# A tenth one-hot table in the first slab of a recommendation tower, and an earlier load of the second slab's ids

**Profile.** One profiled execution on the slowest core, in us unless ns is written; L12 is line 12 of the kernel. 1 busy time (PEld: TensorE's weight loads), 2 busy tenths in 40 slices (PEclk: granted clock), 3 DMA queues, 4 the chain that ended last, 5 costly groups with the idle time before them and its releaser, 6 DMA issues.

```text
span 387.9 us, 8841 instructions
## 1 busy us (share of the span) xinstructions
PE 357.2 (92%) x3125; PEld 351.0 (91%) x3125; DVE 194.0 (50%) x519; ACT 162.1 (42%) x300; POOL 273.4 (71%) x279
## 2 busy tenths in 40 slices
PE   0676697999999999999999999999999999999987
PEld 0666697999999999999999989999999989999987
DVE  1559336674337740775257541774257540762213
ACT  3342376236423634255523634355423734234512
POOL 5777777777777777777777777777777777777000
PEclk9988699999999999999999999999999999999999
DMA  7999332523253323522253323531252123414030
GB/s 175 257 243 281 95 98 63 140 81 102 63 127 98 95 57 82 151 83 67 61 127 98 100 63 88 136 92 57 68 121 89 47 68 79 133 47 91 9 73 3
DMA packets 46283, 38.85 MB, mean 100 GB/s; under 512 B 32766, under 2 KB 39158, under 8 KB 46266
## 3 DMA queue, kind: packets, MB, share of 16 engines
q1 hardware_dynamic: 35390, 18.42, 19.3%
q0 software_dynamic: 8704, 17.84, 16.8%
q10 hardware_dynamic: 2172, 2.37, 2.5%
HBM read 33.06 MB, written 5.55 MB: 100 GB/s over the span
## 4 chain that ended last, share of the span: by engine, by line
POOL 44%; PE 26%; issue 15%; SPq 7%; DMA 6%; ACT 1%; POOLq 0%; DVE 0%; ACTq 0%
POOL rows L408 44%; PE lookup L709 10%; PE gram L744 8%; SPq L292 5%; DMA hot_ids<-ids 3%; PE lookup L725 2%; DMA pair_products<-stage 1%; PE mlp L769 1%; PE mlp L768 1%; PE mlp L770 1%; DMA inter<-pair_products 1%; DMA rows<-tbl,idx 1%; SPq L383 1%; PE lookup L768 0%; POOLq L168 0%
## 5 line engine op out<-in xcount | busy, mean ns | idle before, releaser
L408 POOL DMA_INDIRECT rows<-tbl,idx x272 | 272.7, 1002 | 84.3 <-issue 82.0
L709 PE MATMUL lookup<-hot,table_high 125*128 125x256 f32 x576 | 150.0, 298 | 17.4 <-DVE table_low L583 12.9
L578 DVE TENSOR_SCALAR hot<-hot_rows 128x512 fp32r<-128x512 f16 (+1 forms) x320 | 109.2, 409 | 102.1 <-PE lookup L709 93.4
L709 PE MATMUL lookup<-hot,table_low 125*128 125x256 f32 x576 | 146.2, 291 | 0.0
L709 PEld LDWEIGHTS lookup<-hot,table_high 125*128 125x128 f32 x576 | 115.5, 201 | 19.5 <-issue 15.6
L709 PEld LDWEIGHTS lookup<-hot,table_low 125*128 125x128 f32 x576 | 115.5, 200 | 0.0
L744 PE MATMUL gram<-emb 128*104 128x104 f32 x1024 | 96.7, 255 | 1.1 <-ACT emb L280 0.6
L744 PEld LDWEIGHTS gram<-emb 128*104 128x104 f32 x1024 | 95.4, 172 | 1.6 <-issue 1.6
L472 ACT COPY stage<-gram 104x416 f32<-104x416 f32 x128 | 64.7, 505 | 32.0 <-PE gram L744 32.0
L280 ACT COPY emb<-lookup 128x512 f32<-128x512 f32 (+1 forms) x40 | 21.7, 543 | 101.3 <-PE lookup L709 97.6
L725 PE MATMUL lookup<-ident,rows 128*128 128x128 f32 x272 | 38.9, 276 | 8.7 <-ACT emb L283 7.3
(11 more groups left out here) (81 smaller groups left out, 282.6 us busy)
## 6 DMA issues: line engine op xcount, KB each, us to landing
pair_products<-stage SPq DMA_DIRECT2D x28, 169.0 KB
rows<-tbl,idx POOLq DMA_INDIRECT x272, 2.5
raw<-tbl SPq DMA_DIRECT2D x5, 448.0 KB
hot_ids<-ids SPq DMA_DIRECT2D x8, 256.0 KB, 3.3
raw<-tbl ACTq DMA_DIRECT2D x4, 448.0 KB
inter<-pair_products SPq DMA_DIRECT2D x15, 117.0 KB
hot_ids<-ids SPq DMA_DIRECT2D x8, 192.0 KB, 3.2
hot_ids<-ids SPq DMA_DIRECT2D x8, 128.0 KB, 3.2
```

Source lines behind the costliest of these rows:

```text
L408: nc.gpsimd.indirect_dma_start(rows[h][:, n * EMBED:(n + 1) * EMBED], None, tables[f], bass.IndirectOffsetOnAxis(idx[:, tile, f:f + 1], ax ...
L578: nc.vector.tensor_scalar(hot[:, k, 0:n, :], hot_rows[:, first:first + n, :], float(k), None, ALU.is_equal).then_inc(hot_made, 1)
L709: last = nc.tensor.matmul(lookup[fill % LOOKUP_BANKS][:, n * SLAB:(n + 1) * SLAB], part[t][:, k * EMBED:(k + 1) * EMBED], hot[0:ROW_PARTS, ...
```

**Timings so far.**

| what | value |
|---|---|
| median of 3 runs | 389.98 us (389.89 to 390.4) |
| profiled execution, its own time | 389.67 us |
| its span in the trace | 387.9 us |
| granted TensorE clock, mean | 0.982 |
| busy: PE, POOL, DVE, ACT | 357.2, 273.4, 194.0, 162.1 us |
| chain that ended last | POOL 44%, PE 26%, issue 15%, SP queue 7%, DMA 6% |

**Task.**

```python
e = jnp.stack([tbl_0[ids[:, 0]], ..., tbl_25[ids[:, 25]]], axis=1)
combined = jnp.concatenate([dense[:, None, :], e], axis=1)            # 2048 x 27 x 128
inter = jnp.einsum('bfd,bgd->bfg', combined, combined)
flat = inter[:, iu, ju]                                               # 351 pairs above the diagonal
h = jnp.concatenate([dense, flat, dense], axis=1)
h = jnp.maximum(h @ W_top1 + b_top1, 0.0)                             # 607 -> 512
h = jnp.maximum(h @ W_top2 + b_top2, 0.0)                             # 512 -> 256
y = h @ W_top3                                                        # 256 -> 1
```

**Patch.** In the first slab, the last gathered table (1250 rows, ten chunks of 125) is looked up by one-hots like the nine others: it is loaded on the SP queue ahead of the ninth table, split on ACT and DVE, and its ten chunks are multiplied in the place of the first tile's last bank of transposes. POOL gathers 16 tables instead of 17 for each of the first two tiles. The gather ids are loaded in three pieces instead of two, and the hot ids of the second slab are loaded ahead of the weights; ACT converts them behind the lookups of the first slab.

```diff
+EXTRA_TABLES = GATHER_TABLES[-1:]
+EXTRA_ROWS = 1250
+EXTRA_CHUNKS = EXTRA_ROWS // ROW_PARTS
...
+def bank_slots(slab, b):
+    slots = SLOTS - EXTRA if is_first(slab) else SLOTS
+    return max(0, min(PER_BANK * (b + 1), slots) - PER_BANK * b)
...
 # SP
-            sp.dma_start(idx[:, 1:, :], ids[TILE:, :].rearrange("(n p) f -> p n f", p=TILE)).then_inc(later_idx_loaded, 16)
+            sp.dma_start(idx[:, 1, :], ids[TILE:SLAB, :]).then_inc(second_idx_loaded, 16)
             load_table(sp, 4)
             load_dense(FIRST)
             load_table(sp, 6)
+            sp.dma_start(extra_ids_sb[:, :, :], extra_ids.partition_broadcast(128)).then_inc(extra_ids_loaded, 16)
+            for n in range(EXTRA):
+                load_extra_table(n)
             load_table(sp, 8)
+            sp.dma_start(idx[:, SLAB_TILES:, :], ids[SLAB:, :].rearrange("(n p) f -> p n f", p=TILE)).then_inc(later_idx_loaded, 16)
+            for part in range(len(ID_PARTS)):
+                load_hot_ids(later(FIRST, 1), part)
             sp.dma_start(w1p.rearrange("p (c n) -> p c n", c=PAIR_CHUNKS), ...
...
-            for part in range(len(ID_PARTS)):
-                load_hot_ids(later(FIRST, 1), part)
 # POOL
-                    pool.wait_ge(lookup_filled, (slab - 1) * LOOKUP_FILLS + tile_fill(h, TILE_FILLS - 1) + 1)
+                    pool.wait_ge(lookup_filled, (slab - 1) * LOOKUP_FILLS + tile_fill(h, last_gathered_bank((0, slab - 1))) + 1)
-                for n, f in enumerate(GATHER_TABLES):
+                for n, f in enumerate(GATHER_TABLES[:SLOTS - EXTRA] if slab == 0 else GATHER_TABLES):
...
+            nc.gpsimd.iota(minus_first_extra[:, :], pattern=[[1, 1]], base=0, channel_multiplier=-EXTRA_CHUNKS, ...
 # ACT
+                    if is_first(slab) and (kind, t) == ("hot", 2):
+                        make_extra_rows()
+                        for n in range(EXTRA):
+                            split_extra_high(n)
...
-                        if not is_last(slab):
+                        if not (is_first(slab) or is_last(slab)):
                             for part, when in enumerate((1, 3, 4)):
                                 if t == when:
                                     make_hot_rows(later(slab, 1), part)
+                if is_first(slab):
+                    make_hot_rows(later(slab, 1), 0)
                 mlp_of_previous(0)
...
                 gram_evacuate(slab, 0)
                 if is_first(slab):
+                    for part in range(1, len(ID_PARTS)):
+                        make_hot_rows(later(slab, 1), part)
                     act.wait_ge(w1p_loaded, 16)
 # DVE
+            def extra_steps():
+                for n in range(EXTRA):
+                    dve.wait_ge(extra_high_split, n + 1)
+                    nc.vector.tensor_tensor(extra_low[n][:, :], extra_raw[n], extra_high[n][:, :], ALU.subtract)...
+                dve.wait_ge(extra_rows_made, 1)
+                last = len(UNITS) - 2
+                for k in range(EXTRA_CHUNKS):
+                    if k < ROW_CHUNKS - 1:
+                        dve.wait_ge(hot_chunk_used, (ROW_CHUNKS - 1) * last + k + 1)
+                    elif k == ROW_CHUNKS - 1:
+                        dve.wait_ge(lookup_filled, hot_fill(last) + 1)
+                    nc.vector.tensor_scalar(extra_hot(k), extra_rows[:, :, :], float(k), None, ALU.is_equal)...
...
+                    if is_first(slab) and u == len(UNITS) - 1:
+                        extra_steps()
                     make_hot(slab, u)
 # PE
+            def extra_lookup():
+                fill = tile_fill(0, TILE_FILLS - 1)
+                bank_free(FIRST, fill)
+                for n in range(EXTRA):
+                    pe.wait_ge(extra_low_split, n + 1)
+                    for k in range(EXTRA_CHUNKS):
+                        if n == 0:
+                            pe.wait_ge(extra_hot_made, k + 1)
+                        for part in (extra_high, extra_low):
+                            last = nc.tensor.matmul(lookup[fill % LOOKUP_BANKS][:, n * SLAB:(n + 1) * SLAB],
+                                                    part[n][:, k * EMBED:(k + 1) * EMBED],
+                                                    extra_hot(k)[0:ROW_PARTS, n, :], ...
```

More of the change, by code:

```diff
@@ L37 @@
 SLOTS = GATHERED
+EXTRA_TABLES = GATHER_TABLES[-1:]
+EXTRA = len(EXTRA_TABLES)
+EXTRA_ROWS = 1250
+EXTRA_CHUNKS = EXTRA_ROWS // ROW_PARTS
+assert all(VOCAB[f] == EXTRA_ROWS for f in EXTRA_TABLES)
 FEATURE_ORDER = [0] + [1 + f for f in GATHER_TABLES] + [1 + f for f in ONE_HOT_TABLES]
@@ L136, in part_tables, with gathers_of_bank, last_gathered_bank @@
     return UNITS[lo][0], UNITS[hi - 1][-1] + 1
-def bank_gathers(b):
-    return min(PER_BANK * (b + 1), SLOTS) - PER_BANK * b
+def bank_slots(slab, b):
+    slots = SLOTS - EXTRA if is_first(slab) else SLOTS
+    return max(0, min(PER_BANK * (b + 1), slots) - PER_BANK * b)
+def gathers_of_bank(slab, b):
+    in_first, in_others = bank_slots(FIRST, b), bank_slots(LAST, b)
+    return total(slab, 16 * in_others, 16 * in_first)
+def last_gathered_bank(slab):
+    return max(b for b in range(TILE_FILLS) if bank_slots(slab, b))
 def by_vector(fill):
@@ L159, in previous_user, with build @@
     return 1, max(i for i in range(fills) if i % banks == fill % banks)
-def build(nc, dense_by_slab, ids, ids16, tables, w_inter, w_dense, w2, unit_columns, out):
+def build(nc, dense_by_slab, ids, ids16, extra_ids, tables, w_inter, w_dense, w2, unit_columns, out):
     f32, f32r, i32 = mybir.dt.float32, mybir.dt.float32r, mybir.dt.int32
@@ L181, in build @@
         minus_first_row = sb("minus_first_row", [128, 1], f32)
+        minus_first_extra = sb("minus_first_extra", [128, 1], f32)
         hot = sb("hot", [128, ROW_CHUNKS, 2, SLAB], f32r)
@@ L197, in build, with in_first @@
         w1d_high = sb("w1d_high", [EMBED, HIDDEN1], f32r)
+        with ExitStack() as first_slab:
+            def in_first(name, shape, dt):
+                return first_slab.enter_context(nc.sbuf_tensor(name, shape, dt))
+            with ExitStack() as before_extra_split:
+                extra_raw = [before_extra_split.enter_context(
+                    nc.sbuf_tensor(f"extra_raw{n}", [ROW_PARTS, EXTRA_CHUNKS * EMBED], f32))[:, :] for n in range(EXTRA)]
+            extra_low = [in_first(f"extra_low{n}", [ROW_PARTS, EXTRA_CHUNKS * EMBED], f32r) for n in range(EXTRA)]
+            extra_high = [in_first(f"extra_high{n}", [ROW_PARTS, EXTRA_CHUNKS * EMBED], f32r) for n in range(EXTRA)]
+            extra_ids_sb = in_first("extra_ids_sb", [128, EXTRA, SLAB], i16)
+            extra_rows = in_first("extra_rows", [128, EXTRA, SLAB], f16)
         stage = sb("stage", [128, BLOCK_COLS * GROUPS], f32)
@@ L243, in build @@
         minus_first_row_made = sem("minus_first_row_made")
+        minus_first_extra_made = sem("minus_first_extra_made")
+        second_idx_loaded = sem("second_idx_loaded")
+        extra_ids_loaded = sem("extra_ids_loaded")
+        extra_raw_loaded = [sem(f"extra_raw_loaded{n}") for n in range(EXTRA)]
+        extra_rows_made = sem("extra_rows_made")
+        extra_high_split = sem("extra_high_split")
+        extra_low_split = sem("extra_low_split")
+        extra_hot_made = sem("extra_hot_made")
         ident_zeroed = sem("ident_zeroed")
@@ L272, in mlp_bank, with copy_lookup @@
             return (lookup + gram + mlp)[fill] if is_last(slab) else mlp[fill % MLP_BANKS]
-        def copy_lookup(copy, fill):
+        def copy_lookup(copy, slab, fill):
             bank = lookup[fill % LOOKUP_BANKS]
             h, b = FILLS[fill]
-            if h == "hot":
-                n, f = len(UNITS[b]), 1 + SLOTS + UNITS[b][0]
+            extra = is_first(slab) and (h, b) == (0, TILE_FILLS - 1)
+            if h == "hot" or extra:
+                n, f = (EXTRA, 1 + SLOTS - EXTRA) if extra else (len(UNITS[b]), 1 + SLOTS + UNITS[b][0])
                 return copy(emb[:, :, :, f:f + n, :].rearrange("p h q f j -> p f (h q) j"),
                             bank[:, 0:n * SLAB].rearrange("p (f q j) -> p f q j", f=n, j=GROUP))
-            n = min(PER_BANK, SLOTS - b * PER_BANK)
+            n = bank_slots(slab, b)
             return copy(emb[:, h, :, 1 + b * PER_BANK:1 + b * PER_BANK + n, :].rearrange("p q f j -> p f q j"),
@@ L292, in load_table, with extra_hot @@
                 queue.dma_start(raw[t][part, :], src[part, :]).then_inc(raw_loaded[t], 16)
+        def extra_hot(k):
+            return hot[:, k, 1:1 + EXTRA, :] if k < ROW_CHUNKS else h1_high[:, EXTRA * (k - ROW_CHUNKS):EXTRA * (k - ROW_CHUNKS + 1), :]
         def store_products(queue, tiles, samples):
@@ L327, in load_dense, with load_extra_table @@
                 sp.dma_start(dense_t[:, :], dense_by_slab[slab[1]]).then_inc(dense_loaded, 16)
+            def load_extra_table(n):
+                src = tables[EXTRA_TABLES[n]].rearrange("(p k) d -> p (k d)", k=EXTRA_CHUNKS)
+                for part in (slice(0, EVEN_PARTS), slice(EVEN_PARTS, ROW_PARTS)):
```

(60 more changed lines are left out.)

**Forecast.** The prediction took POOL's stream of gathers to bound the kernel: 2.6 us off for two gathers, 0.4 us back, so 389.98 - 2.2 = 387.8 us, with the PE following; range 386.8 to 389.5.

**Effect.** Run time stayed within half a per cent, down by 0.45%.

The changed kernel took 388.51 us, median of 15 runs (386.78 to 390.99), where the kernel before took 390.62 us in 15 runs (389.56 to 392.41). The ratio is 0.9955, interval 0.9938 to 0.9971: 1.8 us faster, 1.1 to 2.4. The execution that was profiled took 390.99 us, the longest of the 15 (span 389.2 us), so its trace shows what disturbs this kernel at its heaviest; the one of before took 389.67 us, near the shortest of its 15 (389.56). The two traces therefore show where time goes, but not the gain: by them the changed kernel is the longer one.

The account below looks back on a forecast made before the run.

Parts of the forecast that it names:

- Gathers set the pace: On POOL over most of the run: 272 gathers of 1.00 us, about 0.31 us idle before each, 44.6 us a slab.
- Two gathers are worth 2.6 us: On POOL's stream in the first slab: one gather less for each of two tiles, 2 x 1.31 = 2.6 us off.
- 0.4 us back for one more iota and for gathers slowed by more loads: On POOL's stream: 0.4 us lost to an iota ahead of the gathers and 0.7 MB more loads in the first 35 us.
- The ids move only lets the PE follow and is worth nothing in itself: First slab: removes the PE's stall behind ScalarE's 8.24 us wait for ids; only the gathers' 2.2 us count as gain.
- The PE's first products 2 us earlier, the second 0.6 us: PE, first slab: first products about 2 us earlier despite the new lookup; products at 61.17 wait for copies only 0.6 us earlier.
- The other side: First slab: extra and ninth tables land late, 18 one-hots in series, PE loses 5 us; about 391.5 us; slower had chance 0.09.
- The PE then met the stream well before the end: PE against gathers: 0.6 us ahead and 2 us per slab quicker, it meets the shorter stream well before the end.

**Why the prediction was right in its time, and which of its steps failed.**

Main cause: nearly the whole gain comes with the second slab's ids, and the tenth table only about pays for itself. Moving the ids' loads and their conversion alone, with as many gathers as before, gave 388.78 us against 390.3 (ratio 0.9964); the whole change gave a ratio of 0.9955, about 388.5 us against the same 390.3, and the 0.0009 between the two, some 0.35 us, is within the noise. The changed kernel with all gathers still issued gave 390.57 us, 1.8 us more than the ids alone, so the tenth table's work costs about that; taking its two gathers out gives about 2.0 us back. Both of these are uncertain by about 1 us. The tenth table with its two gathers saved, but without the ids, gained nothing (390.49 us against 390.22, ratio 0.9999). The terms -1.5 + 1.8 - 2.0 add up to the measured gain by their making, as they are differences along one path, so the sum is no test of them. Which part of the change gains is shown by these runs; by what way the ids gain is not.

**Gathers set the pace: held, but the length of the stream is not only their number.** The last gather starts at 357.50 us in the trace of before, 358.36 after, 353.99 in the changed kernel with one-input splits, and the span ends 30.4, 30.8 and 30.1 us behind it. With the ids alone and all 272 gathers it starts at 355.78, 1.7 us earlier than before: there the gathers took 995 ns on average instead of 1002, 2.0 us in sum. That trace is of the shortest of its 12 runs.

**Two gathers are worth 2.6 us: nearly.** Put back into the changed kernel they cost about 2.0 us. With one-input splits, the second slab's gathers start at 46.60 us with the table and at 48.96 us without it, 2.4 us; 1.9 us are left at the last gather (traces from two chips).

**0.4 us back for one more iota and for gathers slowed by more loads: failed, in size and in cause.** The table's work cost about 1.8 us. The iota took 0.12 us and the first gather started at 3.26 us, against 3.33 before. Nor are the loads what makes gathers long: with the same loads, but every two-input split on VectorE replaced by a shorter one-input operation, the longest gather took 1.46 us instead of 2.44, and the kernel 385.69 us. A gather that begins just behind the start of such a subtraction waits for its end. The change adds one more subtraction (1.49 us) behind another, and shifts the rest. In the trace of after the added subtraction itself held a gather by only 0.15 us (40.94, 1.10 us), so what counts there is when the other operations meet the gathers. In the traces the gathers of the first 70 us are 7.7 us over 0.946 us each with the table and all gathers, 4.1 us with the ids alone; but the first is of one of the longest runs of its kernel (392.56 us) and the second of the shortest (387.57 us). That the whole 1.8 us are this is not shown: with one-input splits the table and its two gathers were worth 0.6 us by the ratios, 2.4 us by the medians, on two chips. The table's loads, its PE work and its place in the order stay possible causes of a part.

The Trainium skill, "SBUF — State Buffer", section "Who interferes with whom", says that a VectorE instruction with two inputs from SBUF contends with a GpSimd instruction that reads SBUF, that the shared ports are held exclusively, and that the order of issue decides which of the two waits. The trace agrees for these gathers, which read their row numbers from SBUF: the three that began just behind the start of such a subtraction took 1.80 to 2.44 us instead of 0.94. Two inputs are not needed for it here: one-input comparisons held gathers with the same delay of 0.82 us behind their end, only for a shorter time.

**The ids move only lets the PE follow and is worth nothing in itself: failed.** It was worth 1.5 us with all 17 gathers. It does also let the PE follow: without it, the table's lookup stood behind an 11.2 us wait for ScalarE, the PE made 84% of the chain and POOL none. Why the ids gain by themselves stays open. Adding about 7 us of matmuls to the PE behind the first slab, with the ids early, kept most or all of the gain (ratio 0.9971, 0.9947 to 0.9994), which speaks against the PE's lag behind the gathers as the cause. POOL may refill the rows of the first tile only when the PE has transposed them, and the PE is late there behind ScalarE and the ids. At this refill POOL stood 1.70 and 2.02 us in two traces with the ids late, 0.74 in the one with the table as well, and no longer than its usual 0.30 in that of the kernel before; in none of the six traces with the ids early did it stand longer than that. But cutting that wait alone in the kernel before gained nothing (ratio 1.0007); its trace lost the time again in one gather of 3.18 us beside a row of one-hots. Nor was it tried whether the third piece of the gather ids, which the move of the ids also puts behind the tables, has a share.

**The PE's first products 2 us earlier, the second 0.6 us: right way, too small.** They came 4.2 us (46.67 against 50.87) and 2.5 us earlier (58.69 against 61.17). Some 1.7 us of the first are the clock, which the forecast left out: before, the lookup behind the PE's 4.41 us wait for ScalarE took 5.8 us (42.52 to 48.30), at a mean granted clock of 0.56 from 42 to 47 us, mostly the lower level of 1.2 GHz; after, the same lookup took 4.1 us (36.11 to 40.20) at a granted clock of 1.00, the level of 2.4 GHz. The PE then met the stream well before the end, as forecast: it waits for gathers from 183 us on.

**The other side (the table lands late, the first slab loses 5 us on the PE, and that ends at 391.5 us): did not come about.** The one-hots in series cost the PE one wait of 1.38 us. With the table alone, without the ids, the PE's first slab was 5 us late, and that kernel took 390.49 us, no slower than before. That 387.8 us was close to 388.51 is in part luck: the misses of 1.4 us in the cost of the table and 1.5 us in the worth of the ids nearly cancel.

**What to carry to other kernels.**

Where a stream of indirect gathers sets the pace, price new VectorE work by what it does to the gathers, not only by the engine's idle time: a split or a comparison can hold one for its whole length, so long operations are the dear ones. When two streams are within a few us of each other (here gathers and PE), try the halves of a change apart and together: here the ids alone gave nearly the whole gain, the table alone gave nothing, and beside the ids it about paid for itself.

**What the runs showed of the hardware that was not expected.**

A gather's time on POOL hangs on VectorE: 0.946 us with VectorE idle, about 1.04 us on average beside the one-hots' one-input comparisons, up to 2.44 us beside two-input subtractions in the changed kernel, and 3.75 us in the kernel with the table alone, where it began 0.59 us behind the first of three two-input operations in a row and ended 0.82 us behind the third, at 69.29. POOL's timeline of that kernel:

```profile
65.55 3.75 POOL L462 DMA_INDIRECT rows<-tbl,idx  x1 [0.30 <-issue]
```

And DVE's timeline of it:

```profile
64.96 1.77 DVE L688 TENSOR_TENSOR w1p_low<-w1p,w1p_high 117x1536 fp32r<-117x1536 f32 x1
66.63 1.24 DVE L690 TENSOR_TENSOR w_low<-w2r,w_high 128x1024 fp32r<-128x1024 f32 x1
67.76 0.71 DVE L679 TENSOR_TENSOR w1d<-w1d,w1d_again 128x512 f32<-128x512 f32 x1
68.50 0.43 DVE L681 CAST w1d_high<-w1d 128x512 fp32r<-128x512 f32 x1
```

The delay is regular. In the eight traces with the two-input splits in place, 55 gathers began inside a split of over 0.6 us (later than 0.05 us behind its start, ahead of its last 0.12 us). Of these, 54 ended 0.80 to 0.83 us behind its end; the other is the one of 3.75 us. Copies out of the lookup banks (0.67 us and more) let gathers pass: in the traces of before and after, 21 gathers began inside one, ahead of its last 0.2 us, and all took 0.94 or 0.95 us.

Which gather is caught depends on hundredths of a microsecond. With the ids alone three gathers began 0.00 to 0.03 us behind the start of a subtraction and took 0.94 or 0.95 us, while the subtractions took 1.26 to 1.28 us instead of 1.22; in the kernel with the table and all gathers one began 0.07 us behind and took 1.97 us. With the splits replaced, six runs of the changed kernel lay within 1.0 us, where 15 runs of it as it is lay within 4.2 us; but 12 runs of the kernel before, so replaced, still lay within 3.4 us, so the splits are not the only source of scatter.
